# Keys and queries stored by feature, a new order around the merges, and six unread matmuls per step, in a gated linear-attention block with a mixture of experts

## The chip, the cores and the metric

The kernel runs on one core of one Trainium2 chip. The metric is the device time of one execution in microseconds, the median of several runs. The engines named below are TensorE (PE in the rows; its weight loads are PEld), VectorE (DVE), ScalarE (ACT), GpSimd (POOL) and the DMA queue that SyncE issues (SP, SPq).

## What is computed

The reference, cut to what matters here (B = 8 batches, T = 512 tokens, H = 8 heads, M = 8 modes, 64 features for keys and for values):

```python
x = x + attn(layernorm(x)); x = x + ffn(layernorm(x))
# attn:
q, k, v = x @ Wq, x @ Wk, x @ Wv                     # per head
beta, tg = sigmoid(x @ Wbeta), sigmoid(x @ Wtg)      # per head and mode
qr = l2norm(rotary(q, cos, sin)) * 64 ** -0.5        # angles per head and mode
kr = l2norm(rotary(k, cos, sin))
g = log(clip(tg * exp(-softplus(log_decay)), 1e-6))
def step(S, q_t, k_t, v_t, g_t, beta_t):             # scanned over the 512 tokens
    S = S * exp(g_t)
    S = S + outer(k_t, (v_t - k_t @ S) * beta_t)
    return S, q_t @ S
o = sum_m softmax(mode_logits)[h, m] * ys[m]
out = (o * sigmoid(x @ Wg)) @ Wo
# ffn: 8 experts of 128 -> 2*256 -> 128, two of them per token by grouped top-k
```

A rotation needs, for each feature, the vector and its copy with the two halves of 32 features exchanged.

## The kernel before

All data are f32. The program has four parts in this order, each a block of its own between barriers: `project`, `tables`, `recurrence`, `experts`.

`project` goes over the 8 batches as a pipeline. For each batch and each of 4 tiles of 128 tokens TensorE makes queries, keys, gate inputs and values (L289 to L298), ScalarE copies and squares them, VectorE sums the squares (L422, L424). A batch later (`after`) the gates, the logarithms and their running sums are made, and VectorE multiplies queries and keys by their inverse lengths into `win` (L470); GpSimd writes there the first 32 features once more with the sign turned (L508), so that a window of 64 columns starting at 0 or at 32 is either the vector or its exchanged copy. SyncE stores `win` to `KQ_s` token by token, values to `V_s`, and per head 3 rows of gates.

`tables` makes the cosines and sines of all angles, 8 heads, and stores them to `TAB_s`, 8 DMAs of 128 KB for each head (L554).

`recurrence` goes over 64 sequences (head by head, batch by batch), one step per sequence. A sequence is 8 chunks (`c`) of 64 tokens, solved for 4 pairs of modes at once. While TensorE and ScalarE run the chunks of sequence k, VectorE prepares k+1 (masked scores, `take`, L885; then the inverse of 32x32 triangles by elimination, L922 and L923, and two transposes into `TM` and `XO`, L933 and L934) and rotates keys and queries of k+2 (`products` and `total`, L902, L903, L909). Two hand-written tables, `PE_PLACES` and `ACT_PLACES`, say which of these side jobs stand at the two places of each chunk on TensorE and ScalarE. A step on TensorE is:

- four merges of the inverted triangles: `merge(k,0,0)`, `merge(k,0,1)` (L1043, first the halves of chunks 0 to 3, then 4 to 7), `merge(k,1,0)`, `merge(k,1,1)` (L1045), with the scores 3, 4 and 5 of the next sequence (L1059, L1063) between them;
- for each chunk: the values' part of the solve (L1097), reading the state (L1086), outputs (L1132, L1134), first place of the table, the solve's second part (L1106, it needs R, ScalarE's L808), keeping the state (L1111, it needs `Sdec`, ScalarE's L815), second place, writing the state (L1120, it needs W, ScalarE's L863);
- side jobs: scores, keys turned to token rows (`keys`, L1078, ScalarE copies them as KD, L802), and, four times per step, `turn`: the window of sequence k+3 is turned by 16 matmul passes with the identity (L1021), and ScalarE copies it to `kqT` (L787).

ScalarE's side jobs are `exp c` and `next c` (exponentials of decays of a chunk of k+1 and k+2, L795), `keys`, `turn`, and once per head eight `weigh` (L825). VectorE's `take(c)` needs score c and exp c. The order on ScalarE at a step's start is: copy after the first merge, first block, copy after the second, first block, copy after `merge(k,1,0)` (L780), `exp 4`, `exp 5`, then the chunks. SyncE issues all loads of a step in one fixed row, the window of a later sequence last. `experts` follows the recurrence and is not touched.

Of the kernel before, what the change touches and what calls it, by code (L numbers as in the profile page):

```python
# [24 lines left out]
HALF = DK // 2  # L25
# [12 lines left out]
WIN = DK * 3 // 2  # L38
# [38 lines left out]
def program(nc, x, Wq, Wk, Wv, Wbeta, Wtg, mode_logits, log_decay, omega_log, Wg, Wo, gate_w, w13, w2,  # L77
# [5 lines left out]

    KQ_s = dram("KQ_s", (H, B, 128, NT, 2 * WIN))
    V_s = dram("V_s", (H, B, SPAN, SUPER, DV))
    G_s = dram("G_s", (H, B, 2, M, T))
    EG_s = dram("EG_s", (H, B, M, T))
    COL_s = dram("COL_s", (H, B, 128, 3, PAIRS, SUPER))
    TAB_s = dram("TAB_s", (H, 2, 2, HALF, PAIRS, T))
# [95 lines left out]
def project(nc, sems, fresh, x, wq, wk, wv, wbt, rho, tri, ones_c, ident, XN_s, raw, KQ_s, V_s, G_s, EG_s):  # L185

    with ExitStack() as ctx:
# [3 lines left out]
        def ps(name, shape):  # L191
# [9 lines left out]
        ssq, less = sb("ssq", [128, 2, 2, NT, H]), sb("less", [128, 2, 2, NT, H])  # L201
        win = sb("win", [128, NT, H, 2 * WIN])
# [4 lines left out]
        QB, KB = [ps(f"q{i}", [128, 512]) for i in range(2)], [ps(f"k{i}", [128, 512]) for i in range(2)]  # L207
        VB, ZB = ps("v", [128, 512]), ps("z", [128, NT, 2 * HM])
        GB, TB = ps("g", [128, 2, NT, HM]), ps("t", [128, 512])

        (l_x0, l_x1, l_x2, dve_s, xn_done, xt_done, xt_copied, pe_q, pe_k, pe_z, pe_v, freed_q, k_copied, freed_k, freed_v,
         summed, std_in, std_out, ss_in, ss_out, logs_in, logs_out, decay_in, g_done, sums, gt_done, raw_s, exp_in, exp_out,
         lowered, flipped, q_done, halves, put_x0, put_x1, put_v0, put_v1, put_g, put_k) = sems[:39]
        l_x, put_x, put_v = (l_x0, l_x1, l_x2), (put_x0, put_x1), (put_v0, put_v1)

        def in_order(begin, tile, after, end):

            begin(0)
            for b in range(B + 1):
                for i in range(NT):  # L220
                    if b < B:
                        tile(b, i)
                    if b:
                        after(b - 1, i)
                if b < B:
                    end(b)
                    if b + 1 < B:
                        begin(b + 1)

        with nc.Block() as block:  # L230
            @block.sync
            def _(sp):
# [3 lines left out]
                def late(b):  # L236

                    sp.wait_ge(gt_done, 3 * (b + 1))
                    for h in range(H):
                        for u, rows in enumerate((gt, gt2)):  # L240
                            sp.dma_start(G_s[h, b, u], rows[M * h:M * h + M, :]).then_inc(put_g, 16)
                        sp.dma_start(EG_s[h, b], egt[M * h:M * h + M, :]).then_inc(put_g, 16)
                    sp.wait_ge(q_done, b + 1)
                    sp.wait_ge(halves, 2 * NT * (b + 1))
                    for i in range(NT):
                        sp.dma_start(KQ_s[:, b, :, i, :].rearrange("h p e -> p h e"), win[:, i, :, :]).then_inc(put_k, 16)

                for b in range(3):
                    load(b)
                for b in range(B):  # L250
                    sp.wait_ge(xt_copied, b + 1)
                    sp.dma_start(XN_s[b], xT[:, b % 2]).then_inc(put_x[b % 2], 16)
                    if b + 3 < B:
                        sp.wait_ge(xt_done, b + 1)
                        load(b + 3)
                    if b:
                        late(b - 1)
                    sp.wait_ge(freed_v, NT * (b + 1))
                    for i in range(NT):
                        for c2 in range(2):  # L260
                            sp.dma_start(V_s[:, b, :, 2 * i + c2, :].rearrange("h t e -> t h e"),
                                         vv[64 * c2:64 * c2 + 64, b % 2, i, :, :]).then_inc(put_v[b % 2], 16)
                late(B - 1)
                for u in range(2):
                    sp.wait_ge(put_x[u], 16 * (B // 2))
                    sp.wait_ge(put_v[u], 16 * 2 * NT * (B // 2))
                sp.wait_ge(put_g, 16 * 3 * H * B)
                sp.wait_ge(put_k, 16 * NT * B)

            @block.tensor  # L270
            def _(pe):
# [9 lines left out]
                def tile(b, i):  # L281

                    n = NT * b + i
                    lhsT = xT[:, b % 2, 128 * i:128 * i + 128]
                    if i == 0:
                        pe.wait_ge(xt_copied, b + 1)
                    if n >= 2:
                        pe.wait_ge(freed_q, 2 * (n - 1))
                    pe.matmul(QB[n % 2][:, :], lhsT, wq[:, :], start=True, stop=True).then_inc(pe_q, 1)  # L289
                    if n >= 2:  # L290
                        pe.wait_ge(freed_k, n - 1)
                    pe.matmul(KB[n % 2][:, :], lhsT, wk[:, :], start=True, stop=True).then_inc(pe_k, 1)
# [3 lines left out]
                    if n:  # L296
                        pe.wait_ge(freed_v, n)
                    pe.matmul(VB[:, :], lhsT, wv[:, :], start=True, stop=True).then_inc(pe_v, 1)  # L298
# [16 lines left out]
                in_order(begin, tile, after, lambda b: None)  # L315

            @block.scalar
            def _(act):
# [11 lines left out]
                def tile(b, i):  # L330

                    n = NT * b + i
                    act.wait_ge(pe_q, n + 1)
                    if i == 0 and b >= 2:
                        act.wait_ge(q_done, b - 1)
                        act.wait_ge(halves, 2 * NT * (b - 1))
                    act.copy(qk[:, b % 2, 0, i, :], QB[n % 2][:, :]).then_inc(freed_q, 1)
                    if n >= 2:
# [1246 lines left out]
```

## Time and profile before

| what | us |
|---|---|
| median of 3 runs | 4353.59 |
| lowest and highest run | 4347.05, 4381.92 |
| span of the profiled execution | 4385.0 |

The profiled execution is one of its own; the profile gives its span, from its first to its last instruction, and no time around it. The span is 0.7% longer than the median. Busy time over the span: TensorE 87%, VectorE 81%, ScalarE 66%, GpSimd 9%. In the rows, times are from the start of the span; a group's row gives its count, its busy time, the mean of one in ns, and the idle time just before its instructions with what ended it.

### The profile page before, as it was taken

To read this page: it belongs to the slowest core of one execution; us is meant where nothing else is said; L and a number is where in the kernel's file an instruction comes from. 1 tells how busy PE (TensorE), PEld (TensorE's weight loads), DVE (VectorE), ACT (ScalarE), POOL (GpSimd) and SP (SyncE) were. 2 spreads that over 40 slices of the span, in tenths; PEclk is the share of its full clock that TensorE was granted. 3 is DMA by queue.
4 is the path that set the end of the run, shared out by engine and by line. 5 is a ranking of instruction groups with operands and counts; after the bars stand their busy time and mean duration, and the time that the engine had idled before them with its cause. 6 is when DMAs were issued, how large, how long until landed. Compare 5 with 4: busy or idle time off the path is not lost. (4 is left out here: it accounts for less than half of the span.)

```text
span 4385.0 us, 193447 instructions
## 1 busy us (share of the span) xinstructions
PE 3813.9 (87%) x85713; PEld 3121.1 (71%) x85713; DVE 3552.6 (81%) x6909; ACT 2905.5 (66%) x9768; POOL 380.0 (9%) x220
## 2 busy tenths in 40 slices
PE   5513898999999999998999899999998999979999
PEld 2203787788778878777877778777777787766666
DVE  5676898888889988888898889889898988835665
ACT  5743677777677777777776767777677777744443
POOL 1230010000001000000000001000000000000000
PEclk8756899999899999999999989999999999989999
DMA  4664122222222222222221222232222222121110
GB/s 115 166 173 118 49 57 76 57 57 62 70 57 57 69 69 60 62 53 68 57 66 48 75 57 57 59 77 65 53 58 68 66 56 61 45 67 32 34 34 8
DMA packets 311716, 289.21 MB, mean 66 GB/s; under 512 B 137816, under 2 KB 250336, under 8 KB 308832
## 3 DMA queue, kind: packets, MB, share of 16 engines
q1 hardware_dynamic: 310880, 276.83, 24.5%
q8 instruction: 675, 11.06, 1.1%
q14 instruction: 161, 1.32, 0.1%
HBM read 215.92 MB, written 60.82 MB: 63 GB/s over the span
## 5 line engine op out<-in xcount | busy, mean ns | idle before, releaser
L922 DVE TENSOR_TENSOR run_EL<-run_XL 128x30 f32<-128x30 f32 (+14 forms) x1920 | 643.4, 335 | 66.0
L923 DVE TENSOR_TENSOR run_XL<-run_XL,run_EL 128x30 f32<-128x30 f32 (+14 forms) x1920 | 637.3, 332 | 66.0
L1059 PE MATMUL run_SP<-run_KP 64*32 64x128 f32 x8192 | 581.4, 283 | 21.7 <-DVE run_KP L909 12.2
L992 POOL TENSOR_TENSOR run_DB<-run_DB,run_below 128x1024 f32<-128x1024 f32 x128 | 306.5, 2395 | 3213.9 <-DVE run_KP L909 1758.5
L795 ACT ACTIVATE run_DB<-run_DB,run_col 128x64 f32<-128x64 f32 x2048 | 541.4, 350 | 4.7 <-POOL run_DB L992 1.0
L885 DVE TENSOR_TENSOR run_SC<-run_SP,run_DB 128x512 f32<-128x512 f32 x512 | 341.0, 685 | 248.9 <-ACT run_DB L795 156.3
L1059 PEld LDWEIGHTS run_SP<-run_KP 64*32 64x32 f32 x8192 | 426.5, 111 | 94.5 <-issue 68.1
L802 ACT ACTIVATE run_KD<-run_PR,run_col 128x64 f32<-128x64 f32 x2048 | 481.9, 329 | 17.0 <-PE run_PR L1078 9.1
L808 ACT ACTIVATE run_R<-run_KS,run_col 128x64 f32<-128x64 f32 x1792 | 417.1, 325 | 83.2 <-PE run_KS L1086 83.0
L1063 PE MATMUL run_SP<-run_KP 64*32 64x64 f32 x8192 | 413.9, 231 | 8.6 <-issue 8.6
L815 ACT ACTIVATE run_Sdec<-run_S,run_decay 128x64 f32<-128x64 f32 x1536 | 416.3, 372 | 0.0
L1021 PE MATMUL run_PR<-ident,run_win 128*64 128x128 f32 x4096 | 288.4, 284 | 135.0 <-DMA run_win<-KQ_s 113.3
L868 ACT COPY run_S<-run_KS 128x256 f32<-128x256 f32 x448 | 167.3, 373 | 348.2 <-PE run_KS L1120 345.1
L1106 PE MATMUL run_WP<-run_R,run_XN 64*64 64x64 f32 x7168 | 302.4, 223 | 84.7 <-ACT run_R L808 73.5
L1097 PE MATMUL run_WP<-run_V,run_XN 64*64 64x64 f32 x8192 | 356.2, 229 | 16.8 <-issue 16.1
L902 DVE TENSOR_TENSOR run_tmpv<-run_tab,run_kqT 128x1024 f32<-128x1024 f32 x256 | 313.8, 1226 | 60.3 <-ACT run_kqT L787 58.0
L1132 PE MATMUL run_OB<-run_W,run_SC 128*64 128x64 f32 x4096 | 357.5, 232 | 4.5 <-issue 3.1
L1106 PEld LDWEIGHTS run_WP<-run_R,run_XN 64*64 64x64 f32 x7168 | 246.6, 135 | 158.6 <-ACT run_R L808 128.7
L1078 PE MATMUL run_PR<-ident,run_KP 64*64 64x64 f32 x8192 | 301.7, 224 | 56.3 <-ACT run_KD L802 51.9
L1021 PEld LDWEIGHTS run_PR<-ident,run_win 128*64 128x64 f32 x4096 | 229.6, 141 | 165.0 <-DMA run_win<-KQ_s 113.7
L1078 PEld LDWEIGHTS run_PR<-ident,run_KP 64*64 64x64 f32 x8192 | 267.4, 137 | 111.3 <-issue 101.6
L1097 PEld LDWEIGHTS run_WP<-run_V,run_XN 64*64 64x64 f32 x8192 | 307.6, 144 | 35.1 <-issue 34.9
(200 smaller groups left out, 7523.7 us busy)
## 6 DMA issues: line engine op xcount, KB each, us to landing
run_DB<-G_s SPq DMA_DIRECT2D x512, 128.0 KB, 2.9
run_EG<-EG_s SPq DMA_DIRECT2D x128, 512.0 KB, 6.7
KQ_s<-proj_win SPq DMA_DIRECT2D x32, 768.0 KB, 7.5
run_win<-KQ_s SPq DMA_DIRECT2D x64, 384.0 KB
run_tab<-TAB_s SPq DMA_DIRECT2D x64, 256.0 KB, 7.0
run_V<-V_s SPq DMA_DIRECT2D x128, 128.0 KB, 3.1
V_s<-proj_vv SPq DMA_DIRECT2D x64, 128.0 KB, 3.1
TAB_s<-tab_tab SPq DMA_DIRECT2D x64, 128.0 KB, 2.4
```

The costliest lines, as they stand in the source:

```text
L795: last = act.activation(DB[:, p, c, :], DB[:, p, c, :], ACT.Exp, bias=col[:, n % 3, 0, p, c:c + 1])
L802: last = act.activation(KD[:, n % 2, p, c, :], token_rows[:, c % 2, p, :], ACT.Copy, scale=col[:, n % 3, 2, p, c:c + 1])
L808: last = act.activation(R[:, p, :], KS[:, 0, p, :], ACT.Copy, scale=col[:, k % 3, 1, p, c:c + 1])
L815: last = act.activation(Sdec[:, p, :], S[:, c % 2, p, :], ACT.Copy, scale=decay[:, k % 2, p, c:c + 1])
L922: v.link(dve.tensor_tensor(e, bcast(XL[:, r + 1:, r], 2, done), bcast(XL[:, r, 0:done], 1, rows), ALU.mult))
L923: less = dve.tensor_tensor(XL[:, r + 1:, 0:done], XL[:, r + 1:, 0:done], e, ALU.subtract)
L1021: last = pe.matmul(PR[1][64 * e:64 * e + 64, 128 * i:128 * i + 128], win[:, i, off:off + DK], ident[:, :], start=True, stop=True)
L1059: pe.matmul(out[64 * e:64 * e + C, p].rearrange("p (z u) i -> p z (u i)", z=2), KP[f, key, p, t0:t1], KP[f, kq, p, t0:t0 + SPAN], start=Tr ...
L1063: last = pe.matmul(out[64 * e + C:64 * e + SPAN, p, 0::3, :], KP[f, key, p, t1:t1 + C], KP[f, kq, p, t1:t1 + C], start=True, stop=True)
L1078: last = pe.matmul(token_rows[f, z, p, :], KP[f, n % 3, p, t0:t0 + SPAN], ident[f, f], start=True, stop=True)
L1097: last = pe.matmul(WP[f, 0, p, :], XN[f, p, c, :], V[f, k % 2, c, :], start=(p == 0), stop=(c == 0 and p == PAIRS - 1))
L1106: last = pe.matmul(WP[f, 0, p, :], XN[f, p, c, :], R[f, p, :], start=False, stop=(p == PAIRS - 1))
```

## The change

1. `project` no longer builds `win`. VectorE writes queries and keys times their inverse lengths to `unit`, TensorE turns each head's 128 columns (64 keys, 64 queries) with the transpose instruction, 32 per batch, in a further pipeline stage `flush`, and ScalarE and VectorE copy half of them each to `kqF` (4 copies of 128x512 per batch each). `KQ_s` is stored by feature, 2 MB per batch in one DMA; gates and values are stored with 3 and 2 DMAs per batch in place of 24 and 8. GpSimd has no work in it any more. Three PSUM banks in a ring hold queries, keys and values.
2. `tables` makes and stores a third table, the negated sine: 12 DMAs per head in place of 8.
3. In `recurrence` the four `turn` are gone on TensorE and ScalarE. SyncE loads `kqT` directly, with six DMAs, 1 MB per sequence, as the first loads of a step; `kqT` has two buffers. Values are now loaded in pieces of 64 numbers.
4. `exp 4` stands ahead of ScalarE's copy after `merge(k,1,0)`, `score 6` moves from chunk 1 to chunk 0 ahead of `merge(k,1,1)`, `keys 2` and `keys 3` move to the places that two turns had, and `keys 4` to `keys 7` on ScalarE one place earlier.
5. `unread`: five matmuls of identity by identity (128x256) stand ahead of `merge(k,0,0)` and one ahead of `merge(k,0,1)`. Their output in `KS` is overwritten before anything reads it.

```diff
-    KQ_s = dram("KQ_s", (H, B, 128, NT, 2 * WIN))
-    V_s = dram("V_s", (H, B, SPAN, SUPER, DV))
+    KQ_s = dram("KQ_s", (B, 2 * DK, H, T))
+    V_s = dram("V_s", (B, SPAN, NT, 2, H, DV))
...
+                def flush(b, i):
+                    if i == 0:
+                        pe.wait_ge(k_unit, b + 1)
+                        pe.wait_ge(q_unit, b + 1)
+                    for u, filled in enumerate((fill_a, fill_v)):
+                        h = 2 * i + u
+                        if H * b + h >= 2:
+                            pe.wait_ge(filled, H // 2 * b + i)
+                        for t in range(NT):
+                            last = pe.transpose(FB[u][:, 128 * t:128 * t + 128],
+                                                unit[:, b % 2, t, h].rearrange("p z f -> p (z f)"), ident[:, :])
+                        last.then_inc(pe_f, 1)
...
-                            for k in range(2):
+                            for k in range(3):
                                 sp.dma_start(TAB_s[h, k, e, :, q::2, :], tab[at:at + 32, u, k]).then_inc(put[u], 16)
...
+                    act.activation(tab[:, u, 2], ang[:, u], ACT.Sin, scale=-1.0).then_inc(done, 1)
...
-        STEPS = range(-3, NSEQ)
+        STEPS = range(-2, NSEQ)
...
-        PE_PLACES = [[], ["merge"], ["score 6"], ["score 7"], ["keys 0"], ["next 0"], ["keys 1"], [],
-                     ["turn 0"], ["keys 2"], ["turn 1"], ["keys 3"], ["next 1"], ["turn 2"], ["next 2"], ["turn 3"]]
+        PE_PLACES = [[], ["score 6", "merge"], [], ["score 7"], ["keys 0"], ["next 0"], ["keys 1"], [],
+                     ["keys 2"], [], ["keys 3"], [], ["next 1"], [], ["next 2"], []]
...
+                def load_kq(n):
+                    both = KQ_s[n % B, :, n // B, :].rearrange("(z f) t -> f z t", z=2)
+                    for e in range(2):
+                        rows = slice(64 * e, 64 * e + DK)
+                        sp.dma_start(kqT[rows, n % 2, 0::2, :], both).then_inc(l_kq, 16)
+                        for half in range(2):
+                            at, other = 64 * e + HALF * half, HALF * (1 - half)
+                            sp.dma_start(kqT[at:at + HALF, n % 2, 1::2, :], both[other:other + HALF]).then_inc(l_kq, 16)
...
+                    if real(t):
+                        if t >= 2:
+                            sp.wait_ge(rot_k, 2 * (t - 1))
+                            sp.wait_ge(rot_q, 2 * (t - 1))
+                        sp.wait_ge(l_kq, 96 * t)
+                        load_kq(t)
...
                         first_block(1)
+                    prepare_part(k, "exp 4")
+                    if real(k):
                         merged(k, 1, 0)
-                    prepare_part(k, "exp 4")
                     prepare_part(k, "exp 5")
...
-                        dve.wait_ge(act_t, 4 * (b + 1))
+                        dve.wait_ge(l_kq, 96 * (b + 1))
...
+                def unread(k, count):
+                    if k:
+                        pe.wait_ge(act_f, WRITES * k)
+                    for i in range(count):
+                        pe.matmul(KS[:, :, :, :].rearrange("p z a v -> p (z a v)")[:, 0:256], ident[:, :], bcast(ident[:, :], 1, 2), start=True, stop=True)
...
                     if real(k):
+                        unread(k, 5)
                         merge(k, 0, 0)
                     prepare_part(k, "score 3")
                     if real(k):
+                        unread(k, 1)
                         merge(k, 0, 1)
```

TensorE from the end of one step into the next, before: the last solve (L1106), the fourth turn (L1021), the last outputs (L1132), the first merge (L1043) and the start of score 3.

```order
L1106 MATMUL run_WP<-run_R,run_XN 64x64 x8
L1021 MATMUL run_PR<-ident,run_win 64x128 x8
L1132 MATMUL run_OB<-run_W,run_SC 64x64 x4
L1043 MATMUL run_PR<-run_TM,run_SC 32x32 x32
L1059 MATMUL run_SP<-run_KP 32x128 x2
L1063 MATMUL run_SP<-run_KP 32x2x32 x2
```

The turn stood between the last solve and the last outputs; nothing stood between those and the first merge. The same place after, where L1098 is the last solve, L1124 the last outputs, L1146 the unread matmuls and L1035 the first merge:

```order
L1098 MATMUL run_WP<-run_R,run_XN 64x64 x8
L1124 MATMUL run_OB<-run_W,run_SC 64x64 x4
L1146 MATMUL run_KS<-ident 128x256 x5
L1035 MATMUL run_PR<-run_TM,run_SC 32x32 x32
L1051 MATMUL run_SP<-run_KP 32x128 x2
L1055 MATMUL run_SP<-run_KP 32x2x32 x2
```

The turn is gone, and five matmuls stand ahead of the first merge. ScalarE at a step's start, before: the outputs' copy (L876), copies after the first two merges (L778) with the first blocks (L771), the copy after `merge(k,1,0)` (L780), exponentials 4 and 5 (L795, two times four), W of chunk 0 (L863) and the copy after `merge(k,1,1)`.

```order
L876 COPY run_O<-run_OB 128x256
L778 COPY run_ZM<-run_PR 128x4x4x32
L771 ACTIVATE run_XN<-run_XO 32x32x32
L778 COPY run_ZM<-run_PR 128x4x4x32
L771 ACTIVATE run_XN<-run_XO 32x32x32
L780 ACTIVATE run_XN<-run_PR 128x4x4x32
L795 ACTIVATE run_DB<-run_DB,run_col 128x64 x8
L863 COPY run_W<-run_WP 128x256
L780 ACTIVATE run_XN<-run_PR 128x4x4x32
```

Both exponentials came behind the copy after `merge(k,1,0)`. After (L804 are the exponentials, L796 the copies after the second pair of merges):

```order
L884 COPY run_O<-run_OB 128x256
L794 COPY run_ZM<-run_PR 128x4x4x32
L787 ACTIVATE run_XN<-run_XO 32x32x32
L794 COPY run_ZM<-run_PR 128x4x4x32
L787 ACTIVATE run_XN<-run_XO 32x32x32
L804 ACTIVATE run_DB<-run_DB,run_col 128x64 x4
L796 ACTIVATE run_XN<-run_PR 128x4x4x32
L804 ACTIVATE run_DB<-run_DB,run_col 128x64 x4
L871 COPY run_W<-run_WP 128x256
L796 ACTIVATE run_XN<-run_PR 128x4x4x32
```

Exponential 4 now comes ahead of that copy. TensorE in chunk 5 behind its outputs, before: the second turn (L1021), the solve (L1106), keeping the state (L1111), keys to token rows (L1078), writing the state (L1120).

```order
L1021 MATMUL run_PR<-ident,run_win 64x128 x8
L1106 MATMUL run_WP<-run_R,run_XN 64x64 x8
L1111 MATMUL run_KS<-run_Sdec,ident 128x256
L1078 MATMUL run_PR<-ident,run_KP 64x64 x16
L1120 MATMUL run_KS<-run_W,run_KD 64x64 x8
```

Here a side job filled each of the two places. After (L1070 the keys, L1098 the solve, L1103 keeping, L1112 writing):

```order
L1070 MATMUL run_PR<-ident,run_KP 64x64 x16
L1098 MATMUL run_WP<-run_R,run_XN 64x64 x8
L1103 MATMUL run_KS<-run_Sdec,ident 128x256
L1112 MATMUL run_KS<-run_W,run_KD 64x64 x8
```

The keys moved to the first place, and the second is empty.

## Rows read from the trace of the kernel before

**Rows 1.** The span by windows: the tables, and 63 steps of the recurrence

```profile
core 0: us, PE busy (x) PEld busy (x) DVE busy (x) ACT busy (x) POOL busy (x), PEclk, DMA share, GB/s
...
275.10:351.10 76.00, 0.00 (x0) 0.00 (x0) 59.33 (x64) 39.76 (x49) 23.95 (x24) 0.50 0.66 155
...
445.90:3867.00 3421.10, 3169.91 (x81676) 2700.55 (x81676) 2985.58 (x5597) 2449.77 (x8977) 295.89 (x125) 0.95 0.23 61
```

**Rows 2.** Waits of VectorE in the recurrence (us, times, longest); starts of its first transpose

```profile
DVE run_SC L885 <- ACT run_DB L795: 153.1, 62, 5.8
DVE run_SC L885 <- PE run_SP L1063: 88.0, 36, 4.9
DVE run_tmpv L902 <- ACT run_kqT L787: 42.1, 25, 4.1
...
L933 DVE STREAM_TRANSPOSE run_TM<-run_XL x64: 2041/2131/2183, 443.9 to 3862.4; 128x1024 f32<-128x1024 f32 x64
```

**Rows 3.** Windows (columns as above): three whole steps, and one part of the third

```profile
1424.80:1475.00 50.20, 48.08 (x1303) 40.92 (x1301) 46.24 (x89) 38.40 (x143) 4.76 (x2) 1.00 0.24 62
2081.40:2132.40 51.00, 48.40 (x1302) 41.03 (x1300) 45.30 (x86) 39.91 (x146) 4.77 (x2) 1.00 0.23 61
2132.40:2191.60 59.20, 55.37 (x1303) 47.45 (x1301) 49.06 (x92) 38.64 (x143) 4.77 (x2) 0.86 0.20 53
...
2137.00:2154.10 17.10, 16.77 (x304) 15.19 (x306) 10.15 (x12) 8.15 (x25) 0.00 (x0) 0.50 0.13 36
```

**Rows 4.** Timeline of TensorE: second and third merge in the step from 2132.4

```profile
2137.32 0.63 PE L1043 MATMUL run_PR<-run_TM,run_SC 32*32 32x32 f32 x14 [1.67 <-issue]
...
2139.74 3.62 PE L1045 MATMUL run_PR<-run_XO,run_ZM 32*64 32x32 f32 x64
```

**Rows 5.** Timeline of TensorE: two pairs of 128x256 passes, and what follows

```profile
225.36 0.70 PE L309 MATMUL proj_bank_g<-proj_g,set_tri 128*128 128x256 f32 x2
225.90 0.59 PE L310 MATMUL proj_bank_g<-proj_g,set_ones_c 128*128 128x256 f32 x2
226.42 1.09 PE L312 MATMUL proj_bank_t<-set_tri,proj_g 128*64 128x128 f32 x8
```

**Rows 6.** Timeline of TensorE, chunks 4 to 7 of a step and the next first merge

```profile
2108.35 0.63 PE L1097 MATMUL run_WP<-run_V,run_XN 64*64 64x64 f32 x16
...
2119.38 1.15 PE L1078 MATMUL run_PR<-ident,run_KP 64*64 64x64 f32 x32 [0.49 <-ACT run_KD L802]
2120.33 0.66 PE L1120 MATMUL run_KS<-run_W,run_KD 64*64 64x64 f32 x16
...
2125.75 1.09 PE L1021 MATMUL run_PR<-ident,run_win 128*64 128x128 f32 x16
2126.77 0.68 PE L1120 MATMUL run_KS<-run_W,run_KD 64*64 64x64 f32 x16
...
2132.41 1.20 PE L1043 MATMUL run_PR<-run_TM,run_SC 32*32 32x32 f32 x64
```

**Rows 7.** Groups of the whole span: the turns, and ScalarE's weighing

```profile
L1021 PE MATMUL run_PR<-ident,run_win 128*64 128x128 f32 x4096 | 288.4, 284 | 135.0 <-DMA run_win<-KQ_s 113.3 <-issue 11.0 <-ACT run_kqT L787 10.6
L825 ACT ACTIVATE run_tab<-run_tab,weight 128x512 f32<-128x512 f32 x64 | 43.5, 722 | 13.7 <-DMA run_tab<-TAB_s 13.2
```

**Rows 8.** Timelines of ScalarE and VectorE at the start of a step

```profile
2028.92 0.60 ACT L780 ACTIVATE run_XN<-run_PR 128x512 f32<-128x512 f32 x1 [1.45 <-PE run_PR L1045]
2029.55 2.02 ACT L795 ACTIVATE run_DB<-run_DB,run_col 128x64 f32<-128x64 f32 x8
...
2030.71 0.69 DVE L885 TENSOR_TENSOR run_SC<-run_SP,run_DB 128x512 f32<-128x512 f32 x1 [2.48 <-ACT run_DB L795]
```

**Rows 9.** Timelines of SyncE in the tables and VectorE in the projection; one batch by windows

```profile
315.39 32.85 SPq L554 DMA_DIRECT2D TAB_s<-tab_tab  x40
...
237.06 0.68 DVE L436 TENSOR_SCALAR proj_z<-proj_bank_z 128x512 f32<-128x512 f32 x1
...
119.30:147.70 28.40, 15.94 (x44) 8.04 (x45) 19.90 (x38) 19.07 (x35) 5.31 (x8) 0.76 0.69 181
```

More of the change, by code:

```diff
@@ L228, in in_order, with nothing @@
                         begin(b + 1)
+        def nothing(*place):
+            pass
         with nc.Block() as block:
@@ L263, in _ @@
-                late(B - 1)
+                for b in range(B + 2):
+                    if b < B:
+                        sp.wait_ge(xt_copied, b + 1)
+                        sp.dma_start(XN_s[b], xT[:, b % 2]).then_inc(put_x[b % 2], 16)
+                        if b + 3 < B:
+                            sp.wait_ge(xt_done, b + 1)
+                            load(b + 3)
+                    if 1 <= b <= B:
+                        sp.wait_ge(gt_done, 3 * b)
+                        for u, rows in enumerate((gt, gt2)):
+                            sp.dma_start(G_s[b - 1, u], rows[:, :]).then_inc(put_g, 16)
+                        sp.dma_start(EG_s[b - 1], egt[:, :]).then_inc(put_g, 16)
+                    if b < B:
+                        sp.wait_ge(freed, item(b, NT - 1, VALUE) + 1)
+                        for c2 in range(2):
+                            sp.dma_start(V_s[b, :, :, c2].rearrange("t i h v -> t i (h v)"),
+                                         vv[64 * c2:64 * c2 + 64, b % 2].rearrange("t i h v -> t i (h v)")).then_inc(put_v[b % 2], 16)
+                    if b >= 2:
+                        sp.wait_ge(fill_a, H // 2 * (b - 1))
+                        sp.wait_ge(fill_v, H // 2 * (b - 1))
+                        sp.dma_start(KQ_s[b - 2], kqF[:, b % 2]).then_inc(put_k[b % 2], 16)
@@ L281, in tile, with put @@
                 def tile(b, i):
-                    n = NT * b + i
                     lhsT = xT[:, b % 2, 128 * i:128 * i + 128]
+                    def put(what, by):
+                        m = item(b, i, what)
+                        if m >= RING:
+                            pe.wait_ge(freed, m - RING + 1)
+                        pe.matmul(PB[m % RING][:, :], lhsT, by[:, :], start=True, stop=True).then_inc(pe_p, 1)
                     if i == 0:
                         pe.wait_ge(xt_copied, b + 1)
[L287 to L292, printed above, removed]
+                    put(QUERY, wq)
+                    put(KEY, wk)
                     if i == 0 and b:
@@ L295, in tile @@
                     pe.matmul(ZB[:, i, :], lhsT, wbt[:, :], start=True, stop=True).then_inc(pe_z, 1)
-                    if n:
-                        pe.wait_ge(freed_v, n)
-                    pe.matmul(VB[:, :], lhsT, wv[:, :], start=True, stop=True).then_inc(pe_v, 1)
+                    put(VALUE, wv)
                 def after(b, i):
@@ L313, in after @@
                     last.then_inc(sums, 1)
-                in_order(begin, tile, after, lambda b: None)
+                def flush(b, i):
[10 more added lines that the diff above has]
+                        last.then_inc(pe_f, 1)
+                in_order(begin, tile, after, flush, nothing)
             @block.scalar
@@ L384, in end @@
                     act.activation(ez[:, b % 2], z[:, b % 2], ACT.Exp, scale=-1.0).then_inc(logs_out, 1)
-                in_order(begin, tile, after, end)
+                in_order(begin, tile, after, flush, end)
             @block.vector
@@ L488, in after, with flush @@
                             dve.wait_ge(lowered, B)
[L490 to L512 removed]
+                def flush(b, i):
+                    if i == 0 and b >= 2:
+                        dve.wait_ge(put_k[b % 2], 16 * (b // 2))
+                    dve.wait_ge(pe_f, H * b + 2 * i + 2)
+                    dve.tensor_copy(kqF[:, b % 2, 2 * i + 1, :], FB[1][:, :]).then_inc(fill_v, 1)
+                in_order(begin, tile, after, flush, end)
         fresh()
@@ L839, in prepare_part @@
                         exponential(k + 2, i)
-                    if kind == "turn" and real(k + 3):
-                        turned(k + 3, i)
                 for k in STEPS:
```

223 lines of the change are left out of this document (78 added, 145 removed).

## The prediction

> **What bounds the kernel now.** I read first the span by stages [rows 1], cut where the first merge of the first step and of the last one begin. The 63 steps of the recurrence between these take 3421.1 us of 4385.0, 54.3 us a step. TensorE is busy for 3169.9 us of it, VectorE for 2985.6, ScalarE for 2449.8. Two engines are so close to full that neither alone is the bound, so I asked for the waits of VectorE [rows 2]. They are 153.1 + 88.0 + 42.1 = 283.2 us. Its transpose at the end of each inverse starts first at 443.9 and last at 3862.4 [rows 2]: 3418 us for 63 periods, so VectorE's own work with its short gaps is (3418 - 283) / 63 = 49.8 us a step. That is a floor which the change doesn't move: no VectorE work of the recurrence is taken out.
>
> Then I compared single steps [rows 3]. Two steps of full clock take 50.2 and 51.0 us, with TensorE busy for 48.1 and 48.4 of them. A third takes 59.2. In its part from 2137.0 to 2154.1 the granted clock is 0.50, the lower of the two levels (1.2 GHz), while TensorE is busy for 16.77 of the 17.10 us. What it did before: in the middle of the second merge it stood still for 1.67 us waiting for nothing that the profile shows, and in the half clock the third merge takes 3.62 us [rows 4]. The mean clock of the stage is 0.95 [rows 1], so a tenth of it, some 340 us, ran at the lower level, which costs at most half of that, 170 us. The reader is to see here that a step at full clock is already bound by TensorE with its ScalarE partner (50.6 us, the mean of the two) just above VectorE (49.8), and that the rest up to 54.3 is mostly clock.
>
> **The change part by part.** I count in the span of the profiled execution, 4385.0, which lies 31.4 us over the median.
>
> *Turns.* They were 64 x 4 turns of 16 passes, 288.4 us of TensorE [rows 7], 4.5 us a step. What of it lies on the path is read from chunks 4 to 7 [rows 6], which take 2132.41 - 2108.35 = 24.1 us. In chunk 4 the keys take the turn's place and their old one is empty: one side job of about 1 us less, I take 0.85. In chunk 5 the keys stood between keeping and writing the state, behind a wait of 0.49 us for ScalarE: 2120.33 - 2119.38 + 0.49 = 1.4 us go. In chunk 6 the turn took 2126.77 - 2125.75 = 1.0. In chunk 7 it covered the time in which ScalarE copies W, so half of its 1.0 stays as a wait. Together 3.8 us a step. The bounds are 1.3 (chunks 5 and 6 held by ScalarE) and 4.5.
>
> *Score 6.* It is 1 us of TensorE moved from chunk 1 to chunk 0. There it lies on the path. In chunk 1 the next solve waits for ScalarE's R, which stands behind exponential 6 as before, so I count nothing back: +1.0 a step (0 to 1.0).
>
> *Unread matmuls.* One is a pair of 128x256 passes. Such pairs follow each other by 225.90 - 225.36 = 0.54 and 226.42 - 225.90 = 0.52 us [rows 5]. Six are 3.2 us of TensorE. Five of them stand where TensorE, freed of the turns, would come too early for VectorE's inverse. Without them a step of TensorE is 50.6 - 3.8 + 1.0 = 47.8, which is 2.0 under VectorE's 49.8. With them it is 51.0. Two of the 3.2 us are thus hidden in a wait that the change itself opens, and about 1.2 stick out. As the next step's scores 3 and 4 would have waited for VectorE's takes anyway, I take 50.7 (bounds 49.8 and 51.0).
>
> *Exponential 4.* VectorE's take 4 waits for it: in the step shown 2.48 us, because ScalarE first waited 1.45 us for the third merge and copied it [rows 8]. The exponential can start some 2 us sooner, and most of the 153.1 us go. But VectorE is not the longer engine, so this only keeps VectorE from holding TensorE: nothing by itself, already in the 50.7. The waits for `kqT` (42.1) go too, since the load of a sequence is issued a whole step ahead, behind SyncE's store of the outputs and ahead of V, columns and gates. These have a step of slack as well.
>
> *Steps at a change of head.* Seven of them carry eight weighings on ScalarE in chunks 5 to 7, of the 43.5 us of the group [rows 7] 7/8, 38 us. They stay.
>
> *Clock.* What is left of the stage, 3421 - 63 x 50.6 - 38 = 195 us, I put down to the lower clock and to what follows a fall, as VectorE then waits for scores. The bound of 170 is near enough. Three light stretches of a step can start a fall: the first two merges, the third between scores 4 and 5, the fourth behind the values' solve. The unread matmuls thicken the first, score 6 now stands ahead of the fourth, the third stays as it is. I take a third of the 195 as left, 65. The bounds are none and all of it, since no row shows such a matmul beside a merge.
>
> The Trainium skill ("TensorE: Matmul & The Clock Gate", section "Why this matters for your kernels") speaks of idle gaps between bursts of matmuls as what makes the clock drop. In the third step of rows 3 the lower clock began at the 1.67 us stop, but it then lasted for 17.1 us with TensorE busy nearly throughout. By the page alone the matmuls ahead of the first merge keep the clock only where TensorE would be idle there, which it wasn't before; today's falls, which come later in a step, would stay, and the sum would be that of the second rival below.
>
> *Sum of the recurrence.* 63 x 50.7 + 38 + 65 = 3297 us, 124 less than 3421.
>
> *Tables.* They take 76.0 us [rows 1] and get 32 more stores. The last 40 were issued in 32.85 us, 0.82 each with one long one among them [rows 9]: at most 26 us. Some of it hides behind the angles of the first heads. I take 15 (0 to 26).
>
> *Projection.* VectorE gets four copies of 128x512 out of PSUM per batch, 0.68 us each by a like row [rows 9], 2.7 us, ScalarE four as well, TensorE 32 transposes; GpSimd's part and some fifty DMA issues go. A batch takes 28.4 us with VectorE busy for 19.9, but these two wait for each other in turn, so part of the 2.7 lengthens it. For eight batches 22 us at most, less than nothing if the lighter DMA queue shows; I take 10 (-10 to 22).
>
> Together -124 + 25 = -99: 4286 us in the profile's terms, 4255 in the median's.
>
> **The rivals.**
> - *Full clock.* The six matmuls and score 6 keep the clock at its upper level in every step. For it: the two steps at full clock, with the same merges. Against it: the third merge has no new neighbour. It takes the other 65 us: 4190. If TensorE's steps become as short as VectorE's besides, half of 63 x 0.9 = 57 us may go as well, 4161.
> - *No gain.* The clock falls as often as now: the stop of 1.67 us that preceded the fall is not idle time for data, and the matmuls may leave it where it is. Then 130 us are not won: 4385.
> - *Slower.* ScalarE holds chunks 5 and 6 at their present length, because its R, `Sdec`, keys and exponentials stand in one row there. Only 1.35 of 3.8 us come back, while the six matmuls and score 6 are paid in full: 63 x 2.45 = 154 us on the forecast, 4409. It decides from the point where the four chunks give back less than 3.8 - 99 / 63 = 2.2 us. For it: TensorE's wait of 0.49 us on ScalarE [rows 6]. Against it: ScalarE is busy for only 72% of the stage [rows 1].
>
> **How the numbers follow.** Forecast 0.45, full clock 0.21, no gain 0.20, slower 0.14. A measurement of this kernel tells about 1% from no change, 44 us here, so faster means under 4310 and slower over 4397. The forecast's own spread is some 35 us either way, so nine tenths of it count as faster and the rest as the same. With all of the full clock: 0.41 + 0.21 = 0.62. The same: 0.04 and the no-gain case, 0.24. Slower: 0.14. The range runs from the lower end of full clock to the middle between no gain and slower: 4160 to 4395.
>
> **What would show it.** In the profile after, steps of 50 to 51 us at full clock, chunks 4 to 7 of about 20 us, no wait of VectorE for exponential 4 beyond 1 us, a mean clock of the stage near 0.98, and the recurrence beginning some 25 us later. I am wrong if the clock stays at 0.95, if chunks 4 to 7 keep their 24 us, or if the five matmuls end long after VectorE's first transpose, so that TensorE never waits there.

## The result, and the profile after

The changed kernel takes 4428.3 us (median; 4407.3 to 4448.6), the kernel before 4363.4 beside it: a ratio of 1.0155, interval 1.0115 to 1.0195. It is slower by 1.5%, clear of noise, where 4255 was forecast. The profiled execution has a span of 4446.8 us, 61.8 more than [rows 1]'s kernel. The first merge begins at 460.7 (before 446.0), the 63 steps take 3468.0 (3421.1), and what follows is the same: 14.8 + 46.9 + 0.1.

The stage, one step at full clock and its first 9 us, the first 9 us of another step, and a stretch of that step, by windows (columns as in [rows 1]):

```profile
460.70:3928.70 3468.00, 3163.31 (x78528) 2640.94 (x78528) 2997.05 (x5596) 2330.75 (x8734) 295.31 (x125) 0.95 0.30 71
...
1447.09:1497.76 50.67, 47.83 (x1250) 40.04 (x1249) 47.60 (x90) 36.47 (x138) 4.74 (x2) 1.00 0.31 74
...
1447.09:1456.10 9.01, 8.86 (x317) 7.63 (x320) 8.98 (x13) 5.83 (x14) 0.00 (x0) 1.00 0.92 212
...
1016.99:1026.00 9.01, 8.00 (x269) 6.97 (x272) 8.98 (x13) 4.40 (x9) 0.00 (x0) 0.91 0.95 208
...
1024.40:1031.30 6.90, 6.90 (x127) 5.69 (x124) 5.95 (x7) 1.92 (x6) 0.00 (x0) 0.51 0.24 45
```

Against [rows 1] and [rows 3] two things stand out. A good step is no shorter than the good steps before (50.7; before 50.2 and 51.0). And the DMA engines are busy for 0.92 and 0.95 of the first 9 us of a step. Before, the first 9 us of the same three steps as in [rows 3] show:

```profile
1424.80:1433.80 9.00, 9.00 (x340) 8.11 (x340) 7.37 (x12) 6.18 (x15) 0.00 (x0) 1.00 0.55 158
...
2081.40:2090.40 9.00, 8.51 (x316) 7.42 (x314) 5.63 (x8) 7.08 (x16) 0.00 (x0) 1.00 0.51 145
...
2132.40:2141.40 9.00, 7.29 (x226) 6.31 (x225) 7.67 (x11) 3.70 (x6) 0.00 (x0) 0.76 0.51 140
```

TensorE at that place in the changed kernel, timeline of the step from 1016.99 (compare [rows 4]):

```profile
1019.75 1.20 PE L1035 MATMUL run_PR<-run_TM,run_SC 32*32 32x32 f32 x64
...
1021.23 0.71 PE L1051 MATMUL run_SP<-run_KP 64*32 64x128 f32 x9
1022.94 0.27 PE L1051 MATMUL run_SP<-run_KP 64*32 64x128 f32 x1 [1.01 <-issue]
...
1023.18 2.62 PE L1037 MATMUL run_PR<-run_XO,run_ZM 32*64 32x32 f32 x64
```

In the middle of score 4 TensorE stands still for 1.01 us waiting for nothing that the profile shows, and from 1024.4 the granted clock is at the lower of its two levels: the third merge takes 2.62 us. How often that happens is read from TensorE's waits put down to "issue", by line, before:

```profile
PE run_PR L1045 <- issue: 16.7, 33, 1.2
...
PE run_PR L1043 <- issue: 8.8, 8, 1.7
PE run_SP L1063 <- issue: 8.6, 11, 1.3
...
PE run_SP L1059 <- issue: 2.6, 6, 0.9
```

and after, where L1037, L1035 and L1051, L1055 are the same merges and scores:

```profile
PE run_PR L1037 <- issue: 29.6, 32, 2.1
...
PE run_SP L1051 <- issue: 16.2, 17, 1.9
...
PE run_SP L1055 <- issue: 11.7, 10, 2.1
...
PE run_PR L1035 <- issue: 8.0, 5, 2.6
```

Together these stops grew from 37 to 66 us. VectorE's waits (compare [rows 2]) did not go either; added up by take, the wait moved from take 4 (159 us before, 54 after) to take 6 (51 before, 147 after). The lines of the changed kernel:

```profile
DVE run_SC L893 <- ACT run_DB L804: 203.4, 110, 4.8
DVE run_SC L893 <- PE run_SP L1055: 101.8, 115, 2.9
DVE run_tmpv L910 <- PE run_OB L1124: 13.6, 12, 1.4
```

Chunks 4 to 7 of the step from 1447.09 (compare [rows 6]):

```profile
1475.33 0.63 PE L1089 MATMUL run_WP<-run_V,run_XN 64*64 64x64 f32 x16
...
1495.40 2.43 PE L1146 MATMUL run_KS<-ident 128*128 128x256 f32 x10
1497.76 0.41 PE L1035 MATMUL run_PR<-run_TM,run_SC 32*32 32x32 f32 x14
```

They end at 1495.40, after 20.1 us; then five unread matmuls take 2.4.

Last, what feeds TensorE. The DMA view of the changed kernel, 1017 to 1026 us (queue, kind: packets, MB, share of 16 engines; then issues with KB each and the median us to landing):

```profile
q1 hardware_dynamic: 2318, 1.83, 93.0%
q8 instruction: 2, 0.03, 1.6%
...
run_kqT<-KQ_s SPq DMA_DIRECT2D x3, 128.0 KB, 4.3
run_kqT<-KQ_s SPq DMA_DIRECT2D x1, 256.0 KB, 4.3
run_V<-V_s SPq DMA_DIRECT2D x2, 128.0 KB, 3.9
```

TensorE's instructions themselves come in through a queue (q8), in packets of 16 KB, and the profile counts these on the same 16 DMA engines as the data. That they are TensorE's is read from their number: 166,564 instructions of TensorE in the trace, 650 packets, so 256 instructions to a packet.

### The profile page after: what moved, and what is told of

Same layout as the page of the kernel before. It is cut to its first block and busy times, and to the rows that moved or that the text cites. A ratio compares the mean times of both kernels' runs of the same rounds, so it can differ in the third digit from the quotient of the medians.

```text
span 4446.8 us, 186878 instructions
## 1 busy us (share of the span) xinstructions
PE 3825.6 (86%) x82641; PEld 3078.4 (69%) x82641; DVE 3570.1 (80%) x6933; ACT 2804.1 (63%) x9552; POOL 329.4 (7%) x156
## 3 DMA queue, kind: packets, MB, share of 16 engines
q8 instruction: 650, 10.65, 1.0%
## 5 line engine op out<-in xcount | busy, mean ns | idle before, releaser
L1051 PE MATMUL run_SP<-run_KP 64*32 64x128 f32 x8192 | 609.7, 292 | 164.0 <-DVE run_KP L917 139.5
L1051 PEld LDWEIGHTS run_SP<-run_KP 64*32 64x32 f32 x8192 | 443.8, 114 | 237.0 <-issue 205.9
L804 ACT ACTIVATE run_DB<-run_DB,run_col 128x64 f32<-128x64 f32 x2048 | 546.1, 348 | 10.5 <-POOL run_DB L1000 5.0
L1055 PE MATMUL run_SP<-run_KP 64*32 64x64 f32 x8192 | 431.6, 237 | 11.7 <-issue 11.7
L1098 PE MATMUL run_WP<-run_R,run_XN 64*64 64x64 f32 x7168 | 303.8, 224 | 109.2 <-ACT run_R L817 89.3
L1124 PE MATMUL run_OB<-run_W,run_SC 128*64 128x64 f32 x4096 | 356.4, 231 | 34.8 <-ACT run_W L871 30.2
L1098 PEld LDWEIGHTS run_WP<-run_R,run_XN 64*64 64x64 f32 x7168 | 251.4, 137 | 158.2 <-ACT run_R L817 126.7
L1112 PEld LDWEIGHTS run_KS<-run_W,run_KD 64*64 64x64 f32 x7168 | 252.6, 138 | 125.5 <-issue 76.9
L871 ACT COPY run_W<-run_WP 128x256 f32<-128x256 f32 x512 | 193.3, 378 | 230.1 <-PE run_WP L1098 166.5
L1037 PEld LDWEIGHTS run_PR<-run_XO,run_ZM 32*64 32x64 f32 x8192 | 288.9, 148 | 65.6 <-issue 61.7
L1124 PEld LDWEIGHTS run_OB<-run_W,run_SC 128*64 128x64 f32 x4096 | 284.5, 140 | 70.8 <-ACT run_W L871 39.0
L1037 PE MATMUL run_PR<-run_XO,run_ZM 32*64 32x32 f32 x8192 | 307.7, 231 | 29.7 <-issue 29.6
```

What stands on the lines that cost most here:

```text
L804: last = act.activation(DB[:, p, c, :], DB[:, p, c, :], ACT.Exp, bias=col[:, n % 3, 0, p, c:c + 1])
L1037: last = pe.matmul(to[64 * e:64 * e + SPAN], ZM[two, p, c, :], XO[two, p, c, :], start=True, stop=True)
L1051: pe.matmul(out[64 * e:64 * e + C, p].rearrange("p (z u) i -> p z (u i)", z=2), KP[f, key, p, t0:t1], KP[f, kq, p, t0:t0 + SPAN], start=Tr ...
L1055: last = pe.matmul(out[64 * e + C:64 * e + SPAN, p, 0::3, :], KP[f, key, p, t1:t1 + C], KP[f, kq, p, t1:t1 + C], start=True, stop=True)
L1098: last = pe.matmul(WP[f, 0, p, :], XN[f, p, c, :], R[f, p, :], start=False, stop=(p == PAIRS - 1))
L1124: last = pe.matmul(place_of(c - 1), SC[:, 2 + k % 2, p, c - 1, :], W[:, p, :], start=(c == 1 and p == 0), stop=(p == PAIRS - 1))
```

## The experiments

Three numbers are worked out for every run from its trace. *Half clock*: the time at the lower granted clock in the recurrence, summed over the trace's clock records; the stretch at the lower clock in which the first step begins is left out. *Free steps*: the steps without any, away from a change of head, with their mean length. *Stops*: TensorE's idle times over 0.5 us that end 1.1 to 1.8 us after the end of a packet of q8, in us, in all steps together: those that begin 0 to 12 us and 24 to 36 us behind the first merge of a step. Each ratio is to runs of the kernel before taken beside that kernel, whose median lay between 4359.2 and 4377.9, so it isn't the quotient of two medians of this table.

| kernel | median us | ratio to before [interval] | 63 steps | half clock | free steps | stops 0-12 | stops 24-36 |
|---|---|---|---|---|---|---|---|
| before | 4363.4 | 1 | 3421 | 311 | 21, 51.3 | 30 | 44 |
| after | 4428.3 | 1.0155 [1.0115, 1.0195] | 3468 | 352 | 11, 51.8 | 65 | 62 |
| e1 no unread | 4388.3 | 1.0019 [0.999, 1.0048] | 3407 | 567 | 4, 49.5 | 43 | 56 |
| e2 before, with unread | 4445.6 | 1.0161 [1.011, 1.0213] | 3475 | 96 | 38, 53.6 | 5 | 41 |
| e3 score 6 back | 4445.2 | 1.0141 [1.0079, 1.0203] | 3471 | 505 | 6, 51.2 | 67 | 38 |
| e4 exponential 4 back | 4435.3 | 1.0119 [1.0041, 1.0196] | 3473 | 355 | 11, 51.9 | 64 | 51 |
| e5 kqT later | 4389.2 | 1.0013 [0.9977, 1.0049] | 3409 | 184 | 17, 52.2 | 5 | 135 |
| e6 values later | 4441.4 | 1.0137 [1.006, 1.0215] | 3445 | 290 | 13, 51.7 | 55 | 58 |
| e7 both later | 4378.5 | 0.9999 [0.9965, 1.0033] | 3391 | 167 | 17, 52.0 | 2 | 132 |
| e8 both later, 3 unread | 4297.4 | 0.9811 [0.9723, 0.9898] | 3317 | 164 | 16, 50.8 | 2 | 139 |
| e9 spread, 3 unread | 4186.7 | 0.9585 [0.9532, 0.9637] | 3202 | 51 | 42, 49.9 | 4 | 51 |
| e10 spread, 6 unread | 4257.1 | 0.9742 [0.9689, 0.9795] | 3269 | 55 | 39, 51.0 | 4 | 52 |
| e11 e9, score 6 back | 4254.0 | 0.9723 [0.9653, 0.9793] | 3301 | 352 | 26, 49.3 | 4 | 35 |
| e12 e2 with extra loads | 4676.7 | 1.0694 [1.0619, 1.0768] | 3702 | 495 | 9, 54.0 | 72 | 27 |

**One part at a time.** First I undid the parts one by one, and put the unread matmuls alone into the kernel before.

e1:

```diff
                     if real(k):
-                        unread(k, 5)
                         merge(k, 0, 0)
...
-                        unread(k, 1)
                         merge(k, 0, 1)
```

> The changed kernel without its six unread matmuls. Theory P (they lie on the path in full and do nothing for the clock): the six take 200.5 us of TensorE in the changed kernel's profile, 3.1 us a step. Its full-clock steps are about 51.7 us, so without them TensorE would need 48.6 and VectorE's own 49.95 becomes the floor: about 1.5 us a step, 95 us, goes, and the time is about 4335 us (4320 to 4360), no longer than the kernel before. Theory C (they keep the clock up at the first merges, and other light places make it fall): without them the half clock grows beyond the 352 us that the changed kernel's recurrence shows, and the gain is eaten: 4400 to 4450.

Measured 4388.3, between the two. Free steps fall to 49.5 us (only four of them), as theory P has it: of the six, 3.1 us a step, 2.3 were paid. But the half clock grows from 352 to 567 us, as theory C has it, 328 of them in falls that begin within 3 us of a step's first merge: the first merge follows VectorE's transpose by 0.4 us in the median there, in place of 2.9. In the changed kernel no fall begins so early. Both theories are true at once. What makes the clock fall there is not shown: 18 of these 24 falls have no stop of TensorE over 0.5 us in the 5 us ahead.

e2 (the same two lines added to the kernel before, with `unread` as in the change):

> The kernel before with the six unread matmuls and nothing else. Theory P: TensorE, which bounds a full-clock step there too, gets 3.1 us more a step, 195 us in all: about 4555 us (4520 to 4570). Theory C: the half clock, 311 us of the recurrence before, falls to a third, which gives back about 100 to 130 us: 4430 to 4460.

Measured 4445.6: theory C. In the kernel before the six matmuls do what the prediction wanted of them, 311 us of half clock become 96, and the stops at the merges go from 30 to 5 us; but 2.3 us a step more at full clock (53.6 in place of 51.3) outweigh that. Whether the clock stays up because of the matmuls themselves or because the stops are gone, e2 doesn't tell. So something else in the change brings the half clock back to 352.

e3:

```diff
-        PE_PLACES = [[], ["score 6", "merge"], [], ["score 7"],
+        PE_PLACES = [[], ["merge"], ["score 6"], ["score 7"],
```

> The changed kernel with score 6 back in chunk 1, behind the fourth merge. In the changed kernel the stretch from the values' solve to the fourth merge takes 1.87 us at full clock where it took 0.62 before, and chunk 1 is 5.63 us long in both, so score 6 in chunk 0 is on the path. Theory P: 1.2 us a step come back, 78 us: about 4350 us (4340 to 4370). Rival (VectorE's take 6 sets the pace, which then gets its score later): no change or slower, 4420 to 4460.

Measured 4445.2, the rival's number but not by its reason: VectorE does wait for score 6 there, 239 us at take 6, but TensorE waits for VectorE only once, for 1.5 us. The free steps get 0.6 us shorter (six of them only), and the half clock rises to 505: as many falls as before begin 3 to 12 us into a step (43, in the changed kernel 41), but they last 420 us in place of 266. So score 6 in chunk 0 pays for its place with the clock.

e4:

```diff
-                    prepare_part(k, "exp 4")
                     if real(k):
                         merged(k, 1, 0)
+                    prepare_part(k, "exp 4")
```

> The changed kernel with exponential 4 back behind the copy after the third merge. Theory P (TensorE is the bound and VectorE follows it): VectorE's wait moves back from take 6 to take 4 and the time stays within 15 us of the changed kernel, 4415 to 4445. Rival (VectorE's lateness is passed on to TensorE by its scores): about 1 us a step more, 4480 to 4500.

Measured 4435.3: theory P. The wait of VectorE goes back to take 4 (243 us there, 26 at take 6), and the time stays.

**The place of the loads.** None of these explains the half clock of the changed kernel. What was left is that its stops at the merges doubled, and that the DMA engines are full just there; 45 of the 61 falls of its clock begin within 5 us after a stop put down to "issue". What these stops wait for can be counted in the trace. The recurrence of the changed kernel has 84 of them over 0.5 us. All 84 end 1.1 to 1.8 us after a packet of q8 (such moments are 12% of the time), and all 84 stand at the same place of a block of 256 instructions, at the 193rd or 194th counted from TensorE's first. Counted in order, packets and blocks keep step at all of them: TensorE has used up one packet of instructions and waits for the next. So I moved the new loads. In e5 the loads of kqT, in e6 those of the values, in e7 both stand behind those of the gates; e8 is e7 with two and one unread matmuls.

```diff
                 for k in STEPS:
                     a, b, t = k + 1, k + 2, k + 3
-                    if real(t):
...
-                        load_kq(t)
...
                         load_eg(b)
...
+                    if real(t):
...
+                        load_kq(t)
                     if real(k):
                         sp.wait_ge(act_o, k + 1)
```

> The changed kernel with the six loads of kqT issued behind the loads of the gates, ahead of the store of the outputs, so in the middle of a step and not at its start. Theory D (the loads at the start of a step keep the DMA engines busy, with which TensorE's own instructions are fetched too; TensorE stands still in the merges, and the clock falls): the stops for issue at the merges and scores (29.6 + 27.9 us in the changed kernel) shrink to a third, the half clock of the recurrence falls from 352 to some 150 us, and the time to about 4310 us (4280 to 4350). Rival P (the clock falls at the merges because the turns no longer stand at a step's end and TensorE meets VectorE and ScalarE earlier): half clock and time stay, 4410 to 4445.

> The changed kernel with only the two loads of the values (128 KB each, now in pieces of 64 numbers) issued in the middle of a step. Theory D: they are 1 of 5 parts of the bytes that a step's start moves, but half of its packets; half clock 250 us, time about 4370 us (4340 to 4400). Rival P: 4410 to 4445.

> The changed kernel with both, keys and queries and values, loaded in the middle of a step. Theory D: next to no stops at the merges, half clock under 120 us, as in the kernel before with the unread matmuls (96 us), and steps of 51.7 us in most of the recurrence: 4280 us (4260 to 4310). Rival P: 4410 to 4445.

> The same with two unread matmuls ahead of the first merge in place of five (and still one ahead of the second). Theory D with the unread on the path: 1.5 us less TensorE a step at full clock, 50.2 us, which is just above VectorE's 49.95; if the clock holds as well, 4210 us (4190 to 4250). If TensorE now waits at the first merge and the clock falls there, as without any (328 us of half clock in the first 3 us of the steps there): 4280 to 4340.

In e5 the half clock falls to 184 us, as theory D has it, but the time only to 4389.2, between its range and the rival's. The windows of one step show why (its first 9 us, and the 9 from 24 us on):

```profile
1448.96:1457.96 9.00, 9.00 (x331) 7.88 (x334) 5.55 (x9) 6.16 (x14) 0.00 (x0) 1.00 0.34 97
1472.96:1481.96 9.00, 6.93 (x186) 5.99 (x182) 8.14 (x26) 6.71 (x30) 0.00 (x0) 1.00 0.86 188
```

The merges are free, and TensorE is busy for only 6.93 of 9.00 us in chunk 4, where kqT now comes in together with the gates. Its waits by line say the same:

```profile
PE run_PR L1070 <- issue: 48.5, 19, 4.0
PE run_WP L1098 <- issue: 23.9, 11, 3.9
PE run_KS L1078 <- issue: 17.8, 8, 3.1
...
PE run_SP L1055 <- issue: 2.7, 6, 1.0
PE run_SP L1051 <- issue: 1.9, 5, 0.7
```

The stops went where the loads went: from 65 to 5 us at the merges, from 62 to 135 between 24 and 36 us, around chunk 4. e6 alone shows little: 4441.4 is the rival's number, though its half clock (290) lies below that of after. e7 gains 18 us of the steps on e5 and misses its 4280 too. e8 misses its 4210 for the same stops; 4297.4 lies in its second range, but not for the reason given there, as 39 of its 42 falls begin 24 to 36 us into a step and none at the first merge. It is the first kernel faster than before.

**Spread, and the other way round.** e9 to e11 issue the values and the two halves of kqT when the state of chunks 3, 4 and 5 has been copied:

```diff
+                    if real(a):
+                        if real(k):
+                            sp.wait_ge(act_f, WRITES * k + 4)
...
+                        load_v(a)
+                    if real(t):
...
+                        for e in range(2):
+                            if real(k):
+                                sp.wait_ge(act_f, WRITES * k + 5 + e)
+                            load_kq(t, [e])
```

> As e8 (two and one unread matmuls), but the loads moved are spread over chunks 4 to 6: values when the state of chunk 3 is copied, the first half of kqT after chunk 4, the second after chunk 5. In e8 the stops of TensorE that end 1.1 to 1.8 us after an instruction transfer add up to 153 us, 140 of them from 24 to 36 us in a step, where the DMA engines are full. Theory D: there they shrink to the 45 us of the kernel before, the half clock falls from 164 to under 110 us, and the time from 4297 to about 4190 us (4160 to 4230). Rival (the stops follow the loads wherever they stand): the same sum of stops from 36 us on, 4270 to 4310.

> The changed kernel, all six unread matmuls, with the loads spread in the same way: nothing but the place of its new loads is changed. Theory D: full-clock steps of 51.7 us in most of the recurrence, 3320 us with 60 for the rest, time about 4290 us (4260 to 4320). Rival (stops follow the loads): 4370 to 4400, as e7.

> As e9 with score 6 back in chunk 1. If score 6 in chunk 0 is on the path and does nothing for the clock: TensorE's full-clock step is 1 us shorter, below VectorE's 49.95, and 25 to 60 us go: 4130 to 4165. If it keeps the clock at the fourth merge (in e3 the half clock grew from 352 to 505 us without it): 20 to 60 us more than e9.

e12 adds loads to e2 and nothing else; nothing reads them:

```diff
+                def load_extra(k):
+                    sp.wait_ge(l_extra, 64 * k)
+                    for e in range(2):
+                        for z in range(2):
+                            at = 64 * e + HALF * z
+                            sp.dma_start(extra[at:at + HALF, :, 0:T], TAB_s[k // B, z, e, :, 0:3, :]).then_inc(l_extra, 16)
...
+                    if real(k):
+                        load_extra(k)
```

> The other way round: the kernel before with the six unread matmuls (e2: 4445.6 us, half clock 96 us, stops at the merges 4.5 us) and besides, at the start of each step, four loads of 192 KB in rows of 2 KB into a tile that nothing reads. Theory D: the stops at the merges come back (over 30 us in all from 3 to 9 us of the steps), the half clock rises above 200 us, and the time to 4510 us (4485 to 4560). Rival P (only the turns' absence does it): 4435 to 4465.

e10 differs from the changed kernel in the place of eight loads a step, and takes 4257.1 us in place of 4428.3, 3 us under its expected range. By windows, its stage, the first 9 us of a step and that step:

```profile
461.30:3730.00 3268.70, 3027.40 (x78529) 2533.69 (x78529) 2989.73 (x5596) 2324.46 (x8734) 295.24 (x125) 0.99 0.30 76
1401.16:1410.16 9.00, 9.00 (x331) 7.88 (x334) 8.97 (x13) 6.16 (x14) 0.00 (x0) 1.00 0.22 67
...
1401.16:1451.25 50.09, 47.43 (x1249) 39.74 (x1248) 47.48 (x90) 36.40 (x138) 4.75 (x2) 1.00 0.29 76
```

The DMA share of the whole stage is that of after, 0.30. Only where it lies has changed: 0.22 at the merges in place of 0.92. e9, with three unread matmuls fewer, reaches 4186.7 us, the best of all, 0.9585 of before; VectorE there waits for 69 us in all, so a step is now VectorE's own work:

```profile
460.90:3663.10 3202.20, 2945.57 (x78152) 2460.64 (x78152) 2981.68 (x5596) 2323.73 (x8734) 295.29 (x125) 0.99 0.31 77
```

e11 costs 67 us on e9: its free steps are shorter (49.3) but its half clock rises from 51 to 352, the number of its second expectation, and further. The reason is another. The falls that make it up don't begin at the fourth merge: 17 of them, 276 us, begin 2.6 to 3.6 us into a step, some 5 us ahead of the third, each behind a wait of TensorE for VectorE's take of an earlier score. Such waits add up to 53 us, up to 1.4 at a time (e9: 20 us, up to 0.9), and VectorE waits 91 us for score 6 in e11. So score 6 in chunk 0 keeps VectorE on time there. e12 turns e2 into 4676.7 us, far above what theory D asked for. The stage and the first 9 us of a step, and TensorE's waits (L1056 the third and fourth merge, L1054 the first two, L1070 and L1074 scores):

```profile
446.90:4148.70 3701.80, 3430.42 (x82432) 2901.97 (x82432) 2993.01 (x5596) 2449.56 (x8978) 295.61 (x125) 0.93 0.28 69
1512.92:1521.92 9.00, 5.87 (x203) 4.61 (x202) 4.19 (x6) 3.17 (x4) 0.00 (x0) 0.89 0.88 194
```

```profile
PE run_PR L1056 <- issue: 33.8, 31, 2.3
PE run_SP L1074 <- issue: 13.2, 8, 3.1
PE run_SP L1070 <- issue: 11.2, 7, 2.9
PE run_PR L1054 <- issue: 7.2, 4, 2.3
```

With 768 KB more a step at the merges, and with the turns in place, the stops are 72 us and the half clock 495, in place of 5 and 96. So the loads alone bring the stops, also where the turns still stand.

## Why the prediction was wrong, point by point

- *The loads of kqT, put at nothing: the step that failed.* The prediction said of them that they are issued "behind SyncE's store of the outputs and ahead of V, columns and gates" and "have a step of slack". Both are so, and no engine waits for their data. But that place in SyncE's row is the first 9 us of a step, where TensorE takes instructions fastest (317 matmuls and 320 weight loads in 9.01 us, against 1250 and 1249 in the 50.67 of the step), and the DMA engines, busy for 0.92 there, bring these late. Spreading eight loads, the six of kqT and the two of the values, gives back 171 us (4428.3 to 4257.1). In the trace of before it could have been seen: the DMA share is 0.51 to 0.55 there already, and the stop of 1.67 us [rows 4] lies in that stretch. All 65 stops over 0.5 us put down to "issue" in the recurrence of before stand at the boundaries of packets, too.
- *Clock: a third of 195 us left.* Right in e2 (half clock 311 to 96 us) and in e10, where 3269 - 63 x 50.7 - 38 = 37 us are left. Wrong in the changed kernel, where the same sum leaves 236, as the stops bring the falls back.
- *Chunks 4 to 7, 3.8 us:* right, 24.1 to 20.1.
- *Score 6, +1.0:* right in size, from the values' solve to the fourth merge a free step takes 1.87 us in place of 0.62. The prediction counted on it as a neighbour of the fourth merge. e11 shows its place to be worth more than it costs, 67 us, but by keeping VectorE on time; in e3 gain and cost cancel.
- *Unread, 3.2 us with 2.0 hidden:* the group takes 200.5 us, 3.1 a step. TensorE never waits for the inverse behind them but in the first step. Full-clock chain 50.7: e10's free steps have a mean of 51.0 and a median of 50.4, and with three fewer e9's have 49.9, so about 1.1 of the 3.1 stick out, as forecast. In the changed kernel itself, with its stops, 2.3 do (e1).
- *Exponential 4, nothing by itself:* right (e4).
- *Tables +15, projection +10:* VectorE's first angle starts 1.0 us later, so projection gives about 1 and the tables the other 13.8 of 14.8.
- *Rivals.* No gain and slower came near the measured time, but not by their reasons: the matmuls do move the falls (e1, e2), and ScalarE doesn't hold chunks 5 and 6. That the loads collide with something else than what reads them was no rival, and should have been one.

With the loads out of the way the sum holds. In spans e10 has 4249.5 where 4286 was worked out: the recurrence is 28 us shorter than the 3297, and its preparation 10 us cheaper. That the medians agree more closely (4257.1 and 4255) is chance, as the profiled execution of before lay 31 us over its median and that of e10 8 us under.

## What to carry to other kernels

A load whose data has a step of slack can still cost time by where it is issued: look at the DMA share of the stretch, and at what else comes through these engines, TensorE's instructions above all. Issue bulk loads in pieces, spread over the step: in one lump at another place they took the stops along (e7: 132 us there), in three pieces there are about as many as before (e10: 52, before 44). Read the waits for "issue" by line before and after. Matmuls that nobody reads can fill a gap in which the clock would fall (at the first merge 328 us of half clock without them, none with them), but they are paid where they are more than the gap: three gave 4186.7 us where six gave 4257.1.

## What the runs showed of the hardware

- *Instructions come by DMA, and come late when the DMA engines are full.* The stops stand at the boundaries of packets, follow the loads (e5, e7), go with them (e10) and come with added ones (e12). A packet itself takes as long before as after, 1.11 us in the mean; it starts later. In the changed kernel, where the data fill at most 0.3 of the DMA engines in the 3 us after TensorE enters a block of 256 instructions, the packet for the next block starts 0.45 us (median) after that moment, and none of 382 blocks ends in a stop over 0.5 us. Where they fill over 0.8, it starts after 2.19 us, and 76 of 123 blocks do. In all fourteen kernels together it is 1 of 5530 and 759 of 1383. The Trainium skill ("Runtime: NRT & Kernel Launch", section "Instruction fetch mechanics") says that an engine's instruction memory is refilled in blocks of 16 KiB by a DMA queue of its own, and that the cost of a boundary is mostly hidden. The trace agrees on the block (10.65 MB in 650 packets of q8); that it is hidden holds at a DMA share under 0.3, and no longer over 0.8.
- *A stop of 1 us at the merges costs more than itself.* After the one shown the lower clock lasts for 6.8 us, with TensorE busy throughout; after others of that kernel up to 13.7. From e2 to e12 the stops grow by 67 us at the merges, the half clock by 399, and the steps by 227. But not every fall has a stop ahead (45 of 61 in the changed kernel), and not every stop has a fall within 5 us behind it (45 of 84).
- *Left open.* The trace shows when an instruction packet moves, not when it was asked for; that it starts late behind full DMA engines is shown, where it waited meanwhile isn't. Whether the spread loads without any unread matmul are faster still was not tried, nor exponential 4 in that kernel.
